# A pre-layernorm transformer block on eight cores: first transfers ahead of the branch, weights in turn with token tiles, later second-layernorm sums, weight sums moved out of the feed-forward

**Trace summary.** The page is one execution under the profiler, slowest core; times in us unless marked ns, Lnnn a source line. Parts: engine busy times, 40 slices in busy tenths (PEclk is TensorE's granted clock), DMA queues, the critical chain, the costliest instruction groups (busy, mean ns, idle before and its releaser), DMA issues.

```text
span 1732.7 us, 29363 instructions; the slowest of 8 cores (1714.4 to 1732.7 us)
## 1 busy us (share of the span) xinstructions
PE 1654.0 (95%) x9960; PEld 971.5 (56%) x9960; DVE 788.4 (45%) x1116; ACT 887.6 (51%) x1224; POOL 189.3 (11%) x309
## 2 busy tenths in 40 slices
PE   4999999999997798899998999999999999999998
PEld 2544556666564455565565666665566666666665
DVE  4512577777776578832233222322443333332431
ACT  2543678888885433357777777754422222122220
POOL 0100122222222445300000000000000000000000
PEclk9999999999998899999999999999999999999999
DMA  8999877778777845168888888853556355464550
GB/s 226 209 236 260 229 186 179 170 171 196 179 173 160 268 157 191 68 225 287 290 300 296 300 276 309 290 195 122 196 188 210 127 192 182 146 207 146 182 168 30
DMA packets 67881, 351.84 MB, mean 203 GB/s; under 512 B 8208, under 2 KB 21136, under 8 KB 33936
## 3 DMA queue, kind: packets, MB, share of 16 engines
q1 hardware_dynamic: 40464, 280.51, 48.3%
q0 software_dynamic: 12864, 43.52, 14.3%
q10 hardware_dynamic: 14400, 25.83, 4.7%
HBM read 365.04 MB, written 18.87 MB: 222 GB/s over the span
## 4 chain that ended last, share of the span: by engine, by line
PE 77%; DMA 11%; DVE 5%; issue 4%; ACT 2%; POOL 0%; DVEq 0%; ACTq 0%; POOLq 0%; SPq 0%
PE ps L1429 29%; PE ps L1419 22%; PE ps L1246 14%; DMA AR<-w 8%; PE ps L1222 3%; PE ps L1324 2%; PE ps L1265 2%; PE ps L1281 2%; DVE AR L792 2%; DMA AR<-wvr 1%; DVE AR L886 1%; DVE AR L837 1%; PE ps L1290 1%; ACT AR L1105 1%; ACT AR L986 1%
## 5 line engine op out<-in xcount | busy, mean ns | idle before, releaser
L792 DVE SCALAR_TENSOR_TENSOR AR<-AR,small 128x2048 bf16<-128x2048 f32 x128 | 300.7, 2358 | 463.8 <-ACT AR L1105 463.8
L1419 PE MATMUL ps<-AR 128*128 128x384 bf16 x3072 | 502.0, 327 | 7.6 <-ACT AR L1164 7.6
L1429 PE MATMUL ps<-AR 128*128 128x384 bf16 x3072 | 499.4, 326 | 0.1
L1105 ACT ACTIVATE AR<-AR,small 128x2048 bf16<-128x2048 f32 x128 | 255.9, 1999 | 374.6 <-DMA AR<-w 370.0
L1419 PEld LDWEIGHTS ps<-AR 128*128 128x128 bf16 x3072 | 300.6, 98 | 208.7 <-issue 11.4
L1429 PEld LDWEIGHTS ps<-AR 128*128 128x128 bf16 x3072 | 300.6, 98 | 198.9 <-issue 0.4
L1246 PE MATMUL ps<-AR 128*128 128x384 bf16 x1536 | 302.2, 327 | 0.9 <-DVE AR L649 0.9
L986 ACT ACTIVATE AR<-AR 128x2048 f32<-128x2048 f32 x88 | 167.9, 1908 | 126.7 <-DMA AR<-w 97.4
L1246 PEld LDWEIGHTS ps<-AR 128*128 128x128 bf16 x1536 | 149.1, 98 | 93.5 <-issue 3.3
L1037 ACT ACTIVATE AR<-ps,small 128x384 bf16<-128x384 f32 x240 | 135.6, 573 | 45.5 <-PE ps L1281 29.1
L1324 PE MATMUL ps<-AR 128*128 128x384 bf16 x768 | 140.1, 344 | 2.9 <-DVE AR L837 2.9
(11 more groups left out here) (87 smaller groups left out, 940.3 us busy)
## 6 DMA issues: line engine op xcount, KB each, us to landing
AR<-w SPq DMA_DIRECT2D x256, 1024.0 KB, 7.0
AR<-wkq POOLq DMA_DIRECT2D x32, 512.0 KB, 10.5
x2d<-AR POOLq DMA_DIRECT2D x48, 192.0 KB, 3.5
AR<-x2d ACTq DMA_DIRECT2D x16, 576.0 KB, 5.0
y<-AR ACTq DMA_DIRECT2D x48, 192.0 KB, 3.1
AR<-wvr POOLq DMA_DIRECT2D x16, 512.0 KB, 11.7
AR<-xg SPq DMA_DIRECT2D x8, 1024.0 KB, 12.6
AR<-wor POOLq DMA_DIRECT2D x16, 512.0 KB, 10.2
```

The source lines that it names most:

```text
L792: inst = v.scalar_tensor_tensor(out=buf, in0=stg(n)[:, o:o + buf.shape[1]], scalar=TC[1 if k < 64 else 2], in1=buf, op0=ALU.is_ge, op1=ALU ...
L1105: inst = s.activation(out=buf, in_=stg(n)[:, o:o + buf.shape[1]], func=AF.Sign, scale=SGN_S, bias=TB[1 if k < 64 else 2])
L1419: inst = t.matmul(bank(fbank(f))[:, 0:w], wcol(fc, dc), L.x2n(dc, p), start=(dc == 0), stop=(dc == 15))
L1429: inst = t.matmul(bank(NPT * (j % (8 // NPT)) + p)[:, 0:W[p]], wcol(64 + 4 * j + q, c), L.hg(16 * q + c, p), start=(q == 0 and c == 0), st ...
```

**Timings so far.**

| | value |
|---|---|
| three runs, median | 1736.01 us |
| three runs, lowest to highest | 1729.84 to 1882.74 us |
| profiled execution, its own time | 1734.31 us |
| its span, slowest core (core 0, Early) | 1732.7 us |
| spans of cores 0 to 3 (Early) | 1732.7, 1725.4, 1728.1, 1721.8 us |
| spans of cores 4 to 7 (Late) | 1714.4, 1718.9, 1719.5, 1714.5 us |
| core 0: TensorE busy | 1654.0 us (95%) |
| core 0: VectorE, ScalarE, GpSimd busy | 788.4, 887.6, 189.3 us |
| core 0: granted TensorE clock, mean | 0.983 |

**Task.**

```python
def _layernorm(x, axis=-1, eps=1e-5):
    m = jnp.mean(x, axis=axis, keepdims=True)
    v = jnp.var(x, axis=axis, keepdims=True)
    return (x - m) / jnp.sqrt(v + eps)

def absmean_quant(w):
    scale = jnp.mean(jnp.abs(w))
    mask = (jnp.abs(w) >= scale * 0.7).astype(w.dtype)
    return jnp.sign(w) * mask

# attn: causal, softmax(q k^T / sqrt(128)) v, then @ w_out + b_out
# ffn:  h = gelu(x @ absmean_quant(w1).T + b1);  h @ absmean_quant(w2).T + b2
x = x + attn(_layernorm(x), w_qkv, b_qkv, w_out, b_out)
x = x + ffn(_layernorm(x), w1, b1, w2, b2)
```

**Modification.**

- Four transfers or set-ups stand ahead of the branch, common to all cores: the first token tile in two halves, the first quarter of the first V weights, four memsets and the first ScalarE function. Token tile 0 has an address and a semaphore of its own.
- Token tiles 1 and following go out as soon as tile 0 has landed, as far as buffers reach; weight quarter p of group 0 goes out when token tile p-1 has landed. Before, tiles 1 and 2 went one by one and tile 3 waited for the last quarter. The first V product comes after the transposes of tile 1, not of tile 0.
- In the output projection VectorE adds a chunk to the column sum after the next chunk's eviction. The second sum of the second layernorm (of squares) and what follows it come at chunk `S2` (5 Early, 3 Late) and no more directly after the first.
- Early: the sums go from 18, 40, 6 and 64 (V stage, heads, output projection, feed-forward) to 17, 44, 16 and 51.
- Late: quantizing the first feed-forward tiles is interleaved with the last part's normalization on VectorE. The last denominator of attention is computed one output chunk earlier.

The diff, cut to its core:

```diff
     QV = {5: 1, 7: 1, 19: 1, 20: 1}
-    QL = 2
+    QL, QM, QE = 1, 1, {3: 1, 5: 1}
     SUM_D = 2.75
-    NXB, SROT = 7, 2
-    S1 = 1
+    XB = [5, 3, 4, 6, 0, 1, 2]
+    S1, S2 = 1, 3
     FIRST = [(fc, 0) for fc in range(8)] + [(fc, 1) for fc in range(8)]
     STRETCH = 8
-    DW = {6: 0, 7: 1}
+    DW = {6: 0, 7: 3}
 
...
     VLAG = 99
-    SUMS_A, SUM_FROM, SUM_STEP = 18, 12, 1.3
-    SUM_REL = [[10, 26, 44, 60, 76, 92], [10, 34, 58, 82]]
+    SUMS_A, SUM_FROM, SUM_STEP = 17, 12, 1.3
+    SUM_REL = [[10, 26, 44, 60, 76, 92], [10, 30, 50, 70, 90]]
     SUM_HALF = True
-    CQ = {0: ["s"], 1: ["s"], 2: ["s"], 3: ["s"], 4: ["s"], 5: ["s"], 15: ["w"], 16: ["w"], 17: ["w"], 29: ["w"],
-          33: ["w"], 34: ["w"]}
+    CQ = {0: ["s"], 1: ["s"], 2: ["s"], 6: ["s"], 8: ["s"], 10: ["s"], 15: ["w"], 16: ["w"], 17: ["w"], 18: ["s"],
+          20: ["s"], 22: ["s"], 24: ["s"], 26: ["s"], 28: ["s"], 29: ["w"], 33: ["w"], 34: ["w"], 36: ["s"],
+          38: ["s"], 40: ["s"], 42: ["s"]}
     QV = {16: 1, 17: 1, 18: 1, 31: 1, 35: 1, 36: 1}
-    QL = 0
-    SUM_D = 2.5
-    NXB, SROT = 6, 0
-    S1 = 2
+    QL, QM, QE = 0, 0, {}
+    SUM_D = 3.1
+    XB = [3, 4, 5, 0, 1, 2]
+    S1, S2 = 2, 5
     FIRST = [(fc, p) for p in range(3) for fc in range(6)]
...
 
-    after = [[(0, 0)], []]
-    for i in range(2, nk):
+    after = [[]]
+    for i in range(1, nk):
         after.append(([(i - C.VLAG, 1)] if i >= C.VLAG else []) + [(i - 1, 0)])
...
     C.STS, C.STV, C.STP = [], [], []
-    held, count = {}, {b: 16 if b == 0 else 0 for b in range(7)}
+    held, count = {}, {b: 0 for b in range(7)}
+    count[C.XB[0]] = -16
     for n in range(len(out)):
         if n < nk:
-            b = n % C.NXB
+            b = C.XB[n % len(C.XB)]
         else:
-            b = (n - nk + C.SROT) % 3 if n < two else (n - two) % 2
+            b = (n - nk) % 3 if n < two else (n - two) % 2
         count[b] += 16
...
         self.tri = b16(z3 + 7168, 128)
-        self.wvb = lambda g: b16(z1 if g % 2 == 0 else z2, 8192)
+        self.wvq = lambda g, p: b16((WV0 if g % 2 == 0 else z2) + p * 2048, 2048)
         self.vgrp = lambda g, s: b16(r2 + 1024 + 8192 * g, 8192).rearrange(
...
         f32 = lambda o, n: ar32[:, o // 2:o // 2 + n]
-        self.stg = lambda b: f32((st0, st0 + 4096, st2, free, wex, w0)[b], 2048)
+        self.stg = lambda b: f32((st0, st0 + 4096, st2, X0, wex, w0)[b], 2048)
         self.xt = lambda dc: b16(dc * 1152, 1152)
...
         self.tri = b16(58112, 128)
-        self.wvb = lambda g: b16(wk if g % 2 == 0 else x2n, 8192)
+        self.wvq = lambda g, p: b16(WV0 + p * 2048 if g % 2 == 0 else (x2n, x2n + 2048, WV0 + 8192, WV0 + 10240)[p], 2048)
         self.vgrp = lambda g, s: b16(v + 4608 * g, 4608).rearrange(
...
             stg = lambda n: L.stg(C.STS[n])
-            stw = lambda n: (sem[f"st{C.STS[n]}"], C.STV[n])
+            stw = lambda n: (sem[f"st{C.STS[n]}"], C.STV[n]) if n else (sem["x0"], 32)
             OB = [2, 3, 0, 1, 4, 5, 6]
...
                 for n, (kind, i) in enumerate(C.STQ):
-                    if C.EARLY and (kind, i) == ("s", C.SUMS_A + C.NSUM_B + 3):
+                    if C.EARLY and n == NK + C.SUMS_A + C.NSUM_B + 3:
                         q.wait_ge(sem["qmm"], 6 * H)
...
                     if n == 0:
-                        q.dma_start(out=stg(0)[:, 0:1024], in_=xg[0, :, 0:1024]).then_inc(sem["st0"], 16)
                         continue
-                    if n in (1, 2):
-                        q.wait_ge(sem[f"st{n - 1}"], C.STV[n - 1])
-                    if n == 3:
-                        q.wait_ge(sem["wv03"], 16)
+                    if n == 1:
+                        q.wait_ge(*stw(0))
                     src = xg[i] if kind == "x" else w12[i]
...
                     for p in range(4):
+                        if g == 0 and p == 0:
+                            continue
+                        if g == 0:
+                            gp.wait_ge(*stw(p - 1))
                         if g == 1:
                             gp.wait_ge(sem["xn"], 5 + p)
-                        gp.dma_start(out=L.wvb(g)[:, p * 2048:(p + 1) * 2048],
-                                     in_=wvr[g, p]).then_inc(sem[f"wv{g % 2}{p}"], 16)
+                        gp.dma_start(out=L.wvq(g, p), in_=wvr[g, p]).then_inc(sem[f"wv{g % 2}{p}"], 16)
                     gp.dma_start(out=L.bvb[:, g * 512:(g + 1) * 512],
...
             def vector_program(v):
-                v.memset(EPSC, EPS).then_inc(sem["one"], 1)
-                v.memset(ONEC, 1.0).then_inc(sem["one"], 1)
-                v.memset(onesb, 1.0).then_inc(sem["one"], 1)
-                v.memset(ones3, 1.0).then_inc(sem["one"], 1)
-
                 def stats(i):
...
 
-                for i in range(3):
+                for i in range(4):
                     stats(i)
                     norm1(i)
-                stats(3)
                 nv = 0
                 for i in range(2, NK):
-                    if i >= 3:
+                    if i >= 4:
                         if i + 1 < NK:
...
                         norm1(i)
-                    if i >= 2:
-                        for _ in C.VAFTER[i - 2]:
-                            v_evict(nv)
-                            nv += 1
+                    for _ in C.VAFTER[i - 2]:
+                        v_evict(nv)
+                        nv += 1
+                    if i == 3:
+                        stats(4)
                 for n in range(nv, C.NV):
...
                                            op0=ALU.add, op1=ALU.add).then_inc(sem["opev"], 1)
-                    if j >= 1:
-                        v.wait_ge(sem["opev"], n + 1)
-                        if j == 1 and p >= 2:
-                            v.wait_ge(sem["stm"], 2 * p - 3)
-                        if j >= 2:
-                            v.wait_ge(sem["a1"], 15 * p + j - 1)
-                        acc = L.acc1(p)[:, 0:w]
-                        v.tensor_tensor(out=acc, in0=L.x2s(0, p)[:, 0:w] if j == 1 else acc, in1=x2,
-                                        op=ALU.add).then_inc(sem["a1"], 1)
+
+                def x2_add(n):
+
+                    j, p = n % 16, n // 16
+                    if j == 0:
+                        return
+                    w = W[p]
+                    v.wait_ge(sem["opev"], n + 1)
+                    if j == 1 and p >= 2:
+                        v.wait_ge(sem["stm"], 2 * p - 3)
+                    if j >= 2:
+                        v.wait_ge(sem["a1"], 15 * p + j - 1)
+                    acc = L.acc1(p)[:, 0:w]
+                    v.tensor_tensor(out=acc, in0=L.x2s(0, p)[:, 0:w] if j == 1 else acc, in1=L.x2s(j, p)[:, 0:w],
+                                    op=ALU.add).then_inc(sem["a1"], 1)
 
...
                     op_evict(n)
-                    p, i = n // 16 - 1, n % 16 - C.S1
-                    if p >= 0 and i == 1:
+                    p, i = n // 16 - 1, n % 16
+                    if i >= 1:
+                        x2_add(n - 1)
+                    if i == 15:
+                        x2_add(n)
+                    if p >= 0 and i == C.S1 + 1:
                         ln2_mean(p)
-                    if p >= 0 and i == 2:
+                    if p >= 0 and i == C.S2:
                         ln2_var(p)
                         ln2_sub(p, 0)
-                    if p >= 0 and 3 <= i < 11:
-                        ln2_step(p, i - 3)
+                    if p >= 0 and 1 <= i - C.S2 < 9:
+                        ln2_step(p, i - C.S2 - 1)
                     if t1 is None and n == 8:
...
                     nw += 1
+                ln2_mean(NPT - 1)
+                for _ in range(C.QM):
+                    quant(nw)
+                    nw += 1
+                ln2_var(NPT - 1)
+                ln2_sub(NPT - 1, 0)
+                for e in range(8):
+                    ln2_step(NPT - 1, e)
+                    for _ in range(C.QE.get(e, 0)):
+                        quant(nw)
+                        nw += 1
                 for f in range(NF):
-                    if f == 2:
-                        ln2_mean(NPT - 1)
-                        ln2_var(NPT - 1)
-                        ln2_sub(NPT - 1, 0)
-                        for e in range(8):
-                            ln2_step(NPT - 1, e)
                     if f == C.T2A:
...
                     for kind in C.DQ.get(f, []):
-                        if kind == "w":
+                        if kind == "w" and f not in C.DW.values():
                             quant(nw)
...
             def scalar_program(s):
-                s.dma_start(out=stg(0)[:, 1024:2048], in_=xg[0, :, 1024:2048]).then_inc(sem["st0"], 16)
                 s.dma_start(out=L.ident, in_=cbf[:, 0:128]).then_inc(sem["idl"], 16)
...
                 s.dma_start(out=cn, in_=cons).then_inc(sem["cld"], 16)
-                s.wait_ge(sem["one"], 2)
-                s.activation(out=TWARM, in_=ONEC, func=AF.Ln, bias=EPSC)
 
...
 
```

(52 more changed lines are left out.)

**Effect.** Faster: a run takes 1.2% less time than it did.

The changed kernel takes 1714.67 us (median) against 1733.91 us measured beside it; the ratio is 0.9881, 95% interval 0.9864 to 0.9898, so it is 1.2% faster. On all eight cores some executions are disturbed on one die, like the one of 1882.74 us before; the two medians are over all executions, while ratios, means and profiles here are of the undisturbed ones alone, whose mean is 1732.9 us before and 1711.3 us after (1709.10, 1710.14 and 1714.67).

A forecast was written before the change was run, and what follows sets the result against it. It took the slowest core, an Early one, as bound by TensorE, busy 1654 of 1732.7 us, leaving 79 us idle. Gains of 6, 7, 6 and 4 us make 23, less 3 is 20: from 1734 to 1714 us, range 1699 to 1728.

The forecast's parts named there:

- Early stays the slowest: Across cores: an Early core would still end last, though the Late cores, ending 13 to 18 us sooner, gain too.
- The start: V stage start: TensorE's 15.5 us wait, put down to the fourth token tile, would shrink by 6 us.
- Wait for the mean: Output projection: the sum of squares waits 8.7 us for the mean on VectorE; 7 us of it would go.
- Threshold sum: Output projection, chunk 10: the threshold sum waits 8.5 us; its chain would start some chunks earlier, saving 6 us.
- gelu: Feed-forward: TensorE waits 7.6 us for gelu from ScalarE; 13 of 64 sums leave it, saving 4 us.
- 3 us given back: Heads and projection: four and ten more sums on ScalarE may hold up squares and exponentials, costing 3 us.
- The way to 1740 us: Projection: ten sums wait for transfers ahead of the squares, column sums come late, the start's gain is spent; about 1740 us.

**Why the time came out as forecast, though several steps did not.**

**Main cause.** The time is that of the slowest of eight cores. Before, this was an Early core (1732.7 us); the change took nearly 30 us off the Early cores (mean last matmul 1719.9 to 1690.3 us) and 10 off the Late cores (1713.4 to 1703.6), so that a Late core, at 1708.6 us, now ends last. On the Early cores nearly all of the gain lies in the output projection (177.5 to 151.2 us) and the first feed-forward product (517.5 to 511.2). Putting back only the order of the second layernorm's sums lengthened the projection by 14.9 us; putting back only the schedule of weight sums lengthened the projection by 8.7 and the first product by 4.2. Each of these alone made an Early core the slowest again (1711.6 and 1713.7 us). On the Late cores the largest single part found is VectorE's order at the end of the projection: with it put back they end 4.6 us later, the mean time is 1716.4 in place of 1711.3 us, and the ratio to the kernel before is 0.9938 in place of 0.9881.

**"Early stays the slowest" failed.** The forecast saw a gap of 13 to 18 us between the kinds and gave Early 20 us, Late a gain without a number. By its own sum core 0 would end near 1712.7 us, below the spans of all four Late cores before (1714.4 to 1719.5 us) unless they gained too, so the Late cores needed a term of their own. Early gained 30 us (core 0, 37), Late 10. The last 8 us of Early's gain buy nothing: with the slowest Late core at 1708.6 us it makes no difference whether the slowest Early one ends at 1708 or at 1700.5. The forecast of 1714 us met 1714.67 (mean 1711.3) because an undersized gain and an unseen cap nearly balance; that is luck and not a proof of the steps.

**The start: forecast +6 us, in truth -4.4 us on Early (V stage over at 173.8 us against 169.4).** Two steps failed. First a misread line: TensorE's 15.5 us wait for the first normalized half was put down to the fourth tile, but it is a single wait that ends at 15.47 us of the span, so it is the wait for tile 0, the unavoidable first one, and only 1 us of it went (14.44). The second was to look at tiles and queues alone. Tile 3 was indeed ready for its statistics 6 us sooner (29.1 us, not 35.1). But the fourth weight quarter, sent behind token tile 2, came later, at 36.3 us against 27.7, and the first V product, which needs it, stands in TensorE's order ahead of the transposes of tile 2. VectorE, whose order has the normalization of tile 3 ahead of the statistics of tile 4, paused 9.8 us, 6.5 of them with tile 4 there. With the whole start put back the Early cores' V stage ended 5.3 us sooner and the Late cores' 2.5 us sooner; with only the quarters sent at once, 3.0 and 0.5 us sooner. So the spacing is somewhat over half of the cost on Early and little of it on Late, where the last quarter serves at 39.4 to 40.7 us even without the spacing and at 31.9 to 33.6 us with the whole old start. The rest probably lies in the tiles that now go out at once beside the quarters; no run tried this alone.

**Wait for the mean: mechanism right, size off.** The forecast took 7 of the 8.7 us. With the old order back, the two waits are 8.0 us and the projection is 14.9 us longer. Each of the two waits of 4 us is followed by work at half rate: the same pair of sum matmuls takes 1.62 us right behind the wait and 0.81 us otherwise, and the granted clock is 0.50 for 4.8 us behind the first wait and for 3.2 us behind the second, which costs 4 us more; over a 30 us stretch with one such wait it is 0.89 against 1.00. The Trainium skill, page "TensorE: Matmul & The Clock Gate", section "Part 1: The HAM clock gate (the "warmup" mystery)", says that the array's clock has two levels, 1.2 and 2.4 GHz, and follows how busy the array has been recently; the granted clock of 0.50 and the halved rate agree with that. Such a wait should have been priced with the half-rate work behind it. The threshold wait before the change shows the same: the 48 matmuls behind it took 10.6 us, and 8.0 us after the change.

**Threshold sum (6 us) and gelu (4 us): held in kind, the first undersized.** The wait for the threshold sum fell from 8.5 to 0.7 us and came back as 10.3 us on core 0 with the old schedule of weight sums; the projection moved by 8.7 us. In the first feed-forward product the wait of 7.6 us vanished, and the product is 6.3 us shorter, of which the schedule alone gives 4.2.

**3 us given back: did not show.** The heads, with four more weight sums, take 355.0 us against 354.8 with the old schedule, and the projection with ten more is the shorter one. ScalarE had the room: its busy time on core 0 from 540 to 740 us went from 71 to 109 of 200 us while TensorE's busy time rose from 170 to 188 us. The way to 1740 us that the forecast feared, with the new sums in the projection holding up the squares, did not come about.

**What was not forecast.** The last denominator of attention one output chunk earlier is worth 2.4 us of a Late projection (3.9 against the mean of all kernels that have the move): VectorE takes no output chunk before the last attention output, and TensorE waited 2.79 us for that. On the Late cores VectorE used to quantize four weight tiles ahead of the last mean; with that order put back the mean comes at 939.8 us and TensorE waits 10.4 us for it.

**What stays open.** Of the Late cores' 9.8 us the single reversals account for 3 to 6 (4.6 from the order at the end, 2.4 to 3.7 from the denominator by projection or last matmul, less 2.5 to 4.4 from the start), with a noise of some 2 us on each. The old order of the layernorm sums alone costs them nothing (539.4 against 539.5 us for projection and first product together). Whether it costs something together with the old order at the end was not tried. On the Early cores 14.9 (layernorm sums), 12.9 (weight sums) and 1.9 (denominator) less 5.3 (start) make 24.4 of 29.6 us, another 1.4 lies in the heads; the remaining 4 us are not assigned.

**What to carry to other kernels.**

Where different programs run on different cores, price the change on each kind and take the later end: what one kind gains beyond the end of the other is worth nothing. In front of a wait of several microseconds on TensorE, count the half-rate work behind it too. When a transfer is moved behind another, follow not its queue alone but what stands in each engine's order behind its first reader: here a weight quarter that served 8.6 us later held back the normalization of a tile whose statistics were done at 32.0 us until 41.8 us.

**What the runs showed of the hardware that was not expected.**

The branch on the core number costs the two arms unequally. In the chain of waits of the kernel before, GpSimd's queue has a stretch right behind the branch ahead of its first transfers, of 0.59 us on core 0 (the first arm, Early):

```profile
2.73 0.59 issue
3.32 1.72 POOL AR L533 x3
```

and of 7.79 us on core 6 (the second arm, Late):

```profile
2.54 7.79 issue
10.33 1.73 POOL AR L533 x3
```

In the changed kernel the first transfers go out ahead of the branch, but the branch itself comes later and the stretch is still there (SyncE's queue, core 7; the last line is the transfer of tile 2):

```profile
1.48 3.83 SPq L1491
5.31 0.03 issue
5.34 2.19 SPq L1491
...
7.61 5.82 issue
...
13.88 14.68 DMA AR<-xg
```

So the transfers of tiles 1 and 2 go out at 13.5 and 13.9 us, and the DMA share of that core from 10 to 20 us falls to 0.47 from 1.03. Tile 0 landed there at 9.0 us, but its statistics start at 12.4 us, when VectorE is past the branch too:

```profile
12.44 2.47 DVE L629 BATCH_NORM_STATS2 small<-AR 128x6 f32<-128x512 f32 x4 [10.91 <-issue]
```

Before the change they started at 21.45 us on this core, so of the tile's head start 9 us are kept and 3.5 are spent waiting. The Trainium skill, page "Runtime: NRT & Kernel Launch", section "Instruction fetch mechanics", says that a taken branch to a page that is not at hand makes the engine wait for its instructions to be fetched. The long stretch stands in the arm that is jumped to, which agrees; that it is the fetch, no run here shows.
